# A modulated linear layer and a GRU over 256 steps: the step loops written out, and the biases of gates R and G copied into PSUM by ScalarE

## The diff under test

The loops over steps are written out in Python on every engine, so all step numbers and addresses are constants and no hardware loop is left. The bias products, and the splitting of the bias rows that they need, are gone. Instead TensorE sums the two biases of gates R and G once at the start into a column each, VectorE copies these out of PSUM, GpSimd spreads them over 128 columns, and ScalarE copies the wide biases into the gate banks of the next block in steps 4 to 7 of each block; the projections of R and G add onto them. The unread output block, the projection of the block of zeros and the zeroed ends of x1 are gone, and the two VectorE instructions that take gate Z's projection out of PSUM run in steps 8 and 9 instead of 10 and 11. Only the two rows of biases are loaded, in place of 96.

```diff
-    BODY = 4 * BLOCK
-    ITERS = T // BODY
...
-        bias_rows = sb("bias_rows", [96, 2, C])
-        ones = sb("ones", [96, BC], bf16)
+        bias_rows = sb("bias_rows", [2, 2, C])
+        ones = sb("ones", [2, 1])
+        gate_bias_cm = sb("gate_bias_cm", [P, 2, KC])
+        bias_wide = sb("bias_wide", [P, KC, 2, BC])
...
-            with sp.Fori(0, ITERS) as it:
-                for b in range(BODY // BLOCK):
-                    store(it * (BODY // BLOCK) + b, b % 2)
-            store(NB, 0)
-            sp.wait_ge(stored[0], 16 + 16 * (NB // 2))
-            sp.wait_ge(stored[1], 16 + 16 * (NB // 2 + 1))
+                sp.dma_start(out[:, :, (n + 1) * BC:(n + 2) * BC], result[:, n % 2, :, :]).then_inc(stored[n % 2], 16)
...
-            nc.gpsimd.memset(x1[:, :, 0:BC], 0.0)
-            nc.gpsimd.memset(hidden[:, :, BLOCK:SLOTS - 1, 2::3], 0.0)
-            nc.gpsimd.memset(x1[:, :, (1 + NB) * BC:], 0.0).then_inc(x1_ready, 1)
             pool.wait_ge(exponent_ready, 1)
             pool.wait_ge(d_sq_ready, 1)
             nc.gpsimd.tensor_tensor(d[:, :, :], d_sq[:, :, :], minus_half[:, :, :], ALU.pow).then_inc(d_ready, 1)
 
+            pool.wait_ge(bias_ready, 2)
+            for gate in range(2):
+                wide = nc.gpsimd.tensor_copy(bias_wide[:, :, gate, :],
+                                             gate_bias_cm[:, gate, :].unsqueeze(2).to_broadcast([P, KC, BC]))
+            wide.then_inc(wide_ready, 1)
+
             for i in range(GROUPS):
                 pool.wait_ge(lin_ready, i + 1)
                 for k in range(KC):
                     add = nc.gpsimd.tensor_tensor(
-                        x1[:, k, BC + i * GC:BC + (i + 1) * GC],
+                        x1[:, k, i * GC:(i + 1) * GC],
...
+            def seed_gate(parity, gate, k):
+
+                nc.scalar.activation(chunk_bank[parity][k][:, gate * BC:(gate + 1) * BC], bias_wide[:, k, gate, :],
+                                     ACT.Copy).then_inc(gates_seeded, 1)
+
+            act.wait_ge(wide_ready, 1)
+            act.wait_ge(lin_ready, 3)
+            for i in range(2 * KC):
+                seed_gate(0, i // KC, i % KC)
             act.wait_ge(z_seeded, 1)
 
-            with act.Fori(0, ITERS) as it:
-                for s in range(BODY):
-                    t = it * BODY + s
-                    p, j = s // BLOCK % 2, s % BLOCK
-                    for k in range(KC):
-                        act.wait_ge(pre_r[k], t + 1)
-                        nc.scalar.activation(r_gate[k], pre(p, R, k, j, j + 1),
-                                             ACT.Sigmoid).then_inc(r_ready[k], 1)
-                    act.wait_ge(pre_z, t + 1)
-                    nc.scalar.activation(scan_mul[:, :, 2::3], z_pre[:, :, :], ACT.Sigmoid, scale=-1.0)
-                    for k in range(KC):
-                        act.wait_ge(pre_g[k], t + 1)
-                        nc.scalar.activation(hidden[:, k, (s - 1) % SLOTS, 3:3 + PART:3], pre(p, G, k, j, j + 1),
-                                             ACT.Tanh).then_inc(g_ready[k], 1)
-                    seed_z((s + 1) // BLOCK % 2, (s + 1) % BLOCK)
+            for t in range(T):
+                p, j, n = t // BLOCK % 2, t % BLOCK, t // BLOCK
+                for k in range(KC):
+                    act.wait_ge(pre_r[k], t + 1)
+                    nc.scalar.activation(r_gate[k], pre(p, R, k, j, j + 1), ACT.Sigmoid).then_inc(r_ready[k], 1)
+                act.wait_ge(pre_z, t + 1)
+                nc.scalar.activation(scan_mul[:, :, 2::3], z_pre[:, :, :], ACT.Sigmoid, scale=-1.0)
+                for k in range(KC):
+                    act.wait_ge(pre_g[k], t + 1)
+                    nc.scalar.activation(hidden[:, k, (t - 1) % SLOTS, 3:3 + PART:3], pre(p, G, k, j, j + 1),
+                                         ACT.Tanh).then_inc(g_ready[k], 1)
+                if t + 1 < T:
+                    seed_z((t + 1) // BLOCK % 2, (t + 1) % BLOCK)
+                if n + 1 < NB and j in (4, 5, 6, 7):
+                    if j == 4:
+                        act.wait_ge(lin_ready, GROUPS)
+                    seed_gate(1 - p, (j - 4) // KC, j % KC)
...
-            dve.wait_ge(ld_bias, 16)
-            for group in (64, 32):
-                rows = bias_rows[group:group + 32, :, :]
-                own(nc.vector.tensor_tensor(rows, rows, high(rows), ALU.subtract))
             modulate(1)
             scale_x(3)
-            rows = bias_rows[64:96, :, :]
-            nc.vector.tensor_tensor(rows, rows, high(rows), ALU.subtract).then_inc(bias_ready, 1)
+            dve.wait_ge(bias_summed, 1)
+            nc.vector.tensor_copy(gate_bias_cm[:, :, :], z_rec_bank[:, KC * B:KC * B + 2 * KC]
+                                  .rearrange("p (g k) -> p g k", g=2)).then_inc(bias_ready, 1)
...
+                if n > 0 and j in (4, 5):
+                    finish(n - 1, j - 4)
+                if n + 1 < NB and j in (8, 9):
+                    if j == 8:
+                        dve.wait_ge(z_ready, n + 1)
+                    take_z(1 - p, j - 8)
...
-            def in_bias(parity, gate, m, steps):
-
-                return nc.tensor.matmul(pre(parity, gate, m, steps.start, steps.stop),
-                                        high(bias_rows[:, :, :])[:, gate // 2, m * P:(m + 1) * P],
-                                        ones[:, 0:(steps.stop - steps.start) * B], start=False, stop=True,
-                                        skip_group_check=True)
-
-            HALVES = (slice(0, BLOCK // 2), slice(BLOCK // 2, BLOCK))
-            BIAS_AT = dict(zip(range(8, BLOCK), [(gate, m, half) for m in range(KC) for gate in (R, G)
-                                                         for half in HALVES]))
-
-            def bulk(j, n, p):
-
+            def bulk(n, j):
+
+                p = n % 2
                 m, k = j % 4 // KC, j % KC
                 if j < 4:
-                    if j == 0:
-                        pe.wait_ge(ld_wout, 16)
-                    mm = out_tile(1 - p, m, k)
-                    if j == 3:
-                        mm.then_inc(y_ready, 1)
-                else:
+                    if n > 0:
+                        mm = out_tile(1 - p, m, k)
+                        if j == 3:
+                            mm.then_inc(y_ready, 1)
+                elif n + 1 < NB:
+                    if j == 8:
+                        pe.wait_ge(gates_seeded, 2 * KC * (n + 2))
                     if j == 4:
-                        pe.wait_ge(x1_ready, 1 + GROUPS)
+                        pe.wait_ge(x1_ready, 1 + (n + 1) * GROUPS // NB)
                     mm = in_tile(n + 1, 1 - p, (Z, R, G)[j // 4 - 1], m, k)
...
+            pe.wait_ge(ld_bias, 16)
+            pe.wait_ge(bias_ready, 1)
+            for gate in range(2):
+                for k in range(KC):
+                    at = KC * B + gate * KC + k
+                    mm = nc.tensor.matmul(z_rec_bank[:, at:at + 1], bias_rows[:, gate, k * P:(k + 1) * P], ones[:, :],
+                                          start=False, stop=True, skip_group_check=True)
+            mm.then_inc(bias_summed, 1)
...
             pe.wait_ge(lin_ready, 3)
-            pe.wait_ge(x1_ready, 2)
+            pe.wait_ge(x1_ready, 1)
             for gate in (Z, R, G):
                 if gate == R:
-                    pe.wait_ge(bias_ready, 1)
+                    pe.wait_ge(gates_seeded, 2 * KC)
                 for m in range(KC):
                     for k in range(KC):
                         mm = in_tile(0, 0, gate, m, k)
-                    if gate != Z:
-                        in_bias(0, gate, m, slice(0, BLOCK))
...
-            with pe.Fori(0, ITERS) as it:
-                for s in range(BODY):
-                    t = it * BODY + s
-                    p, j = s // BLOCK % 2, s % BLOCK
-                    n = it * (BODY // BLOCK) + s // BLOCK
-                    before = (s - 1) % SLOTS
-
-
-                    gate_products(R, t, p, j, lambda k, lo, hi: h_parts(k, before, lo, hi),
-                                  h_ready, g_ready[1], h_rest, h_rest2, pre_r)
-
-                    pe.wait_ge(z_seeded, t + 1)
-                    for m in range(KC):
-                        for k in range(KC):
-                            for wp in range(PARTS):
-                                mm = rec(z_rec_bank[:, m * Z_GROUPS * B:(m * Z_GROUPS + PARTS) * B], Z, m, k, wp,
-                                         h_parts(k, before, 0, PARTS), m == 0 and k == 0 and wp == 0)
-                    mm.then_inc(rec_z, 1)
-
-
-
-
-                    gate_products(G, t, p, j, rh_parts, rh_ready, r_ready[1], rh_rest, rh_rest2, pre_g)
-
-
-                    bulk(j, n, p)
-                    if j in BIAS_AT:
-                        in_bias(1 - p, *BIAS_AT[j])
+            for t in range(T):
+                p, j, n = t // BLOCK % 2, t % BLOCK, t // BLOCK
+                before = (t - 1) % SLOTS
```

(110 more changed lines are left out.)

## The program it belongs to

```python
    def _L0_cond_ref(Efou, y, weight):
        ys = y * scale                                    # scale = 256 ** -0.5
        d = jax.lax.rsqrt(jnp.einsum('bi,io->bo', ys * ys, weight * weight) + EPS)
        return jnp.einsum('bsi,io->bso', Efou * ys[:, None, :], weight) * d[:, None, :]

    def _L1_cond_ref(X, h0, Wxz, bxz, Whz, bhz, Wxr, bxr, Whr, bhr, Wxh, bxh, Whh, bhh, Whq, bhq):
        Xz = jnp.einsum('btc,hc->tbh', X, Wxz) + bxz
        Xr = jnp.einsum('btc,hc->tbh', X, Wxr) + bxr
        Xh = jnp.einsum('btc,hc->tbh', X, Wxh) + bxh

        def step(H, xs):
            xz, xr, xh = xs
            Z = jax.nn.sigmoid(xz + H @ Whz.T + bhz)
            R = jax.nn.sigmoid(xr + H @ Whr.T + bhr)
            H_tilda = jnp.tanh(xh + R * H @ Whh.T + bhh)
            H_new = Z * H + (1.0 - Z) * H_tilda
            return (H_new, H_new @ Whq.T + bhq)
        _, Ys = jax.lax.scan(step, h0, (Xz, Xr, Xh))
        return jnp.transpose(Ys, (1, 0, 2))

    x = x + _L0_cond_ref(x, cond_1024, L0_cond_weight)
    x = x + _L1_cond_ref(x, cond_1024, ...)               # h0 = cond_1024
```

## Baseline

| what | value |
|---|---|
| time, median of 3 | 682.16 us (681.14 to 682.66) |
| profiled execution: its own time, and its span in the trace | 683.9 us, 682.0 us |
| TensorE products (PE) busy | 649.7 us, 95% of the span, 16076 instructions |
| TensorE weight loads (PEld) busy | 612.8 us, 90% |
| VectorE (DVE) busy | 456.9 us, 67%, 3690 instructions |
| ScalarE (ACT) busy | 201.5 us, 30%, 1543 instructions |
| GpSimd (POOL) busy | 16.2 us, 2% |
| granted TensorE clock, 0 to 39 us, 41 us to the end | 1.00, 0.50 |
| chain that ended last, share of PE | 94% |

### Its profile

The page is one execution under the profiler, slowest core; times in us unless marked ns, Lnnn a source line. Parts: engine busy times, 40 slices in busy tenths (PEclk is TensorE's granted clock), DMA queues, the critical chain, the costliest instruction groups (busy, mean ns, idle before and its releaser), DMA issues.

```text
span 682.0 us, 38427 instructions
## 1 busy us (share of the span) xinstructions
PE 649.7 (95%) x16076; PEld 612.8 (90%) x16076; DVE 456.9 (67%) x3690; ACT 201.5 (30%) x1543; POOL 16.2 (2%) x17
## 2 busy tenths in 40 slices
PE   4799999999969999999979999999996999999998
PEld 2399999999969999999978999999996999999997
DVE  3966676767647676766756667676764767676675
ACT  2033333333323333333332333333332333333332
POOL 2510000000000000000000000000000000000000
PEclk9965555555555555555555555555555555555555
DMA  7000000000000000000000000000000000000000
GB/s 258 0 11 5 3 12 3 12 4 12 4 7 12 4 11 5 3 12 4 11 7 11 5 3 12 3 12 4 12 4 7 12 4 11 5 3 12 4 11 11
DMA packets 7026, 9.32 MB, mean 14 GB/s; under 512 B 848, under 2 KB 5200, under 8 KB 6832
## 3 DMA queue, kind: packets, MB, share of 16 engines
q1 hardware_dynamic: 6288, 6.17, 2.7%
q10 hardware_dynamic: 544, 0.46, 0.2%
HBM read 4.40 MB, written 2.23 MB: 10 GB/s over the span
## 4 chain that ended last, share of the span: by engine, by line
PE 94%; issue 3%; DVE 2%; DMA 1%; SPq 0%; DVEq 0%; ACT 0%
PE chunk_bank L486 51%; PE z_rec_bank L486 16%; PE chunk_bank L446 12%; PE y_bank L452 6%; PE z_bank L446 6%; DMA x<-x_cm 1%; PE chunk_bank L459 1%; DVE xs L319 1%; PE r_bank L439 1%; PE chunk_bank L439 1%; PE y_bank L439 0%; DVE lin L329 0%; DVE bias_rows L360 0%; DVE r_hidden L402 0%; SPq L202 0%
## 5 line engine op out<-in xcount | busy, mean ns | idle before, releaser
L486 PEld LDWEIGHTS chunk_bank<-hidden,w_part 128*128 128x128 bf16 x6144 | 198.4, 106 | 27.5 <-issue 10.6
L486 PE MATMUL chunk_bank<-hidden,w_part 128*128 128x8 bf16 x6144 | 210.6, 173 | 9.6 <-issue 9.6
L486 PE MATMUL chunk_bank<-r_hidden,w_part 128*128 128x8 bf16 x6144 | 206.3, 169 | 0.3 <-DVE r_hidden L402 0.3
L486 PEld LDWEIGHTS chunk_bank<-r_hidden,w_part 128*128 128x128 bf16 x6144 | 184.6, 105 | 8.1 <-DVE r_hidden L402 0.4
L486 PE MATMUL z_rec_bank<-hidden,w_part 128*128 128x24 bf16 x3072 | 148.7, 201 | 6.9 <-issue 6.9
L425 DVE TENSOR_TENSOR_SCAN hidden<-scan_mul,hidden 128x24 f32<-128x24 f32 x512 | 80.8, 199 | 75.7 <-ACT hidden L281 70.3
L486 PEld LDWEIGHTS z_rec_bank<-hidden,w_part 128*128 128x128 bf16 x3072 | 123.7, 111 | 7.2 <-issue 7.2
L398 DVE TENSOR_TENSOR r_hidden<-r_bank,hidden 128x8 f32<-128x8 f32 x256 | 42.6, 166 | 127.7 <-ACT r_bank L275 127.7
L278 ACT ACTIVATE scan_mul<-z_pre 128x16 f32<-128x16 f32 x256 | 57.1, 223 | 203.8 <-DVE z_pre L410 203.8
L275 ACT ACTIVATE r_bank<-chunk_bank 128x8 f32<-128x8 f32 x256 | 41.5, 162 | 233.5 <-PE chunk_bank L486 233.5
L446 PE MATMUL chunk_bank<-x,w_in 128*128 (+1 forms) x272 | 101.4, 479 | 0.0
(11 more groups left out here) (48 smaller groups left out, 304.6 us busy)
## 6 DMA issues: line engine op xcount, KB each, us to landing
out_cm<-result SPq DMA_DIRECT2D x17, 128.0 KB, 2.1
x<-x_cm SPq DMA_DIRECT2D x4, 512.0 KB, 9.9
w_rec<-w_rec_cm SPq DMA_DIRECT2D x1, 768.0 KB, 8.8
w_in<-w_in_cm SPq DMA_DIRECT2D x1, 768.0 KB, 9.9
w_mod<-w_mod_cm ACTq DMA_DIRECT2D x1, 256.0 KB, 3.1
w_out<-w_out_cm SPq DMA_DIRECT2D x1, 256.0 KB, 9.6
bias_rows<-gate_bias ACTq DMA_DIRECT2D x1, 192.0 KB, 3.2
cond<-cond_cm SPq DMA_DIRECT2D x1, 8.0 KB, 2.7
```

Source lines behind the costliest of these rows:

```text
L486: return nc.tensor.matmul(cols, w_part[wp][:, gate, k, m * P:(m + 1) * P], moving, start=first, stop=True, skip_group_check=True)
```

## On the chip

The edit saved 3.5% of the run time.

The changed kernel takes 658.38 us (657.43 to 658.71) against 682.08 us: the ratio is 0.9652 (0.9635 to 0.9668), 23.7 us less. The forecast was 655.7 us in a range of 651 to 662.

A forecast was written before the change was run, and what follows sets the result against it. The prediction took one chain of steps on TensorE, 95% busy, as the bound: 682.2 - 8.5 (bias products) - 16.5 (loop returns) - 1.0 (start) - 0.5 (pairs left out) = 655.7 us, range 651 to 662.

The forecast's parts named there:

- the stops are the three returns; all 16.5 us go: TensorE's waits with no releaser, 9.6 + 6.9 us, are the three returns to the loop's start; written out, 16.5 us go.
- the loads of ScalarE's table lie inside the stops: Three of four loads of ScalarE's table lie inside TensorE's stops at the loop's returns and go with them.
- a bias product costs 0.07 us of the path, 8.5 us in all: Between block products and gate R: 128 bias products at 0.07 us make 9.0 us, of which 8.5 us were counted.
- ScalarE's copies cost nothing: ScalarE's four bias copies per block fall where it is idle (30% busy), so they cost nothing.
- the start gives 1.0 us of the 2.3 us that TensorE waits for xs: At the start, VectorE's bias subtractions go, but GpSimd's broadcasts stand ahead of the sums x1: 1 us gained of 2.3.
- the 16 pairs left out give 0.5 us: First block's output products and last block's projections left out; tanh and scan take nearly as long: about 0.5 us gained.
- The strongest other way: Fetching the four times longer code stalls 5.5 us at every block, adding 66 us, near 740 us; slower got 0.03.

## Afterwards

### Why the prediction was right in its time, and where it was off

**The main cause is the written-out loops.** The kernel gained 23.7 us (682.1 to 658.4). With the loops alone written out, it gained 16.6 us (682.5 to 665.9, ratio 0.976 with an interval of 0.9743 to 0.9776). In the kernel before TensorE stood still at each of the three returns to the loop's start, once for about 3.3 us ahead of gate R and once for about 2.2 us ahead of gate Z, with no releaser in the profile. In the changed kernel not one such wait is left in 256 steps.

**Step: "the stops are the three returns; all 16.5 us go".** Right. By the starts of the steps the returns cost 5.8 + 5.9 + 5.6 = 17.3 us, a little over the 16.5 us of idle time. That they come with the return and not with the number of steps or the length of the code was shown by a body of 32 steps in place of 64: seven returns in place of three, 702.5 us, 20.0 / 4 = 5.0 us for each one more. The Trainium skill, on its page Runtime: NRT & Kernel Launch, in the section "Instruction fetch mechanics", says that code is fetched ahead in sequence only, and that a taken branch out of the fetched window forces a fetch before execution goes on. The traces agree: stops at each return, none in straight code of four times the length. The fetches show as well. TensorE's code, by its amount, is what comes in the 134 packets of 16 KB on one queue of the kernel before, one about every 5 us in straight code. At the first return a packet runs from 191.84 to 192.88 us, inside the first stop (191.14 to 194.47), and the next from 195.04 to 196.05, about the start of the second stop (195.28 to 197.47). At all ten returns, three here and seven with the body of 32 steps, both stops end 1.3 to 1.7 us after the end of such a packet. Why a return needs two of them is not shown.

**Step: "the loads of ScalarE's table lie inside the stops".** Right. In the kernel before ScalarE's load ended at 194.48 us, and its first sigmoid waited for TensorE until 195.21. It is a second layer, though: with only TensorE's loop written out the kernel gained 9.4 us (682.4 to 673.0), and 2.8 to 3.0 us of each return stayed, now ScalarE's return (2.48 us) and its table load (1.28 us). So TensorE's loop alone is not enough, and ScalarE's must go with it; what VectorE's return costs was not separated. The fourth load, in the kernel before beside the first block's projections (33.57 to 34.85 us), came to stand in step 0 of the changed kernel, which the prediction did not have.

**Step: "a bias product costs 0.07 us of the path, 8.5 us in all".** Right in its mechanism, 1.1 us too large. A block of 16 steps fell from 39.03 to 38.57 us: 0.46 / 8 = 0.058 us for each product, 7.4 us in 16 blocks. The gap between the pair of block products and gate R fell by the full 0.07 us (0.64 to 0.57), but gate R then takes 0.69 us to gate Z in place of 0.67.

**Step: "ScalarE's copies cost nothing".** Right: 64 copies of 272 ns, and no step with a copy is longer than 2.43 us.

**Step: "the start gives 1.0 us of the 2.3 us that TensorE waits for xs".** This one failed, in sign. The wait (for the scaled x, xs) did go, and not by the subtractions alone: two scalings of x took 1.28 us in place of 2.35, with no sums of GpSimd beside them any more. Gate R's first product came 2.8 us earlier (31.65 in place of 34.46), of which 1.3 us are an earlier arrival of x. But the second step started only 0.2 us earlier, and counted from the moment at which x had arrived it started 1.1 us later (29.33 us after the first scaling of x in place of 28.24; the four traces with the old start-up have 27.7 to 28.2, the three with the new one 28.5 to 29.3). What TensorE no longer waited for ahead of step 0 it waited for inside it, first before and then after the change:

```profile
36.32 0.56 PE L486 MATMUL chunk_bank<-r_hidden,w_part 128*128 128x8 bf16 x12 [0.27 <-DVE r_hidden L402]
```

```profile
34.20 0.46 PE L473 MATMUL chunk_bank<-r_hidden,w_part 128*128 128x8 bf16 x12 [1.32 <-DVE r_hidden L397]
34.96 0.20 PE L473 MATMUL chunk_bank<-r_hidden,w_part 128*128 128x8 bf16 x2 [0.31 <-DVE r_hidden L401]
36.18 0.48 PE L473 MATMUL chunk_bank<-r_hidden,w_part 128*128 128x8 bf16 x10 [1.01 <-DVE r_hidden L401]
```

The 1.3 us after the change stand behind ScalarE's table load (32.41 to 33.69 us), the other two behind held splits of VectorE.

The step took TensorE's wait for the end of the start-up. A second chain ended just behind it: GpSimd's sums x1 for all 256 steps ran until 36.24 us before and 36.10 after, and as long as they run VectorE's splits of the reset product stand (1.95 us for two that otherwise take 0.28). Before the change this cost TensorE 0.3 us, so there was little to win ahead of it. The change had put GpSimd's broadcasts of the biases in front of those sums: 2.2 us of work, and 11.9 us of idle time ahead of it, since they need a column that VectorE copies only at 23.89 us. The sums thus ended 28.4 us after the first scaling of x in place of 27.2.

Two runs showed it. With the biases read straight from their column and no broadcasts the sums ended at 33.15 us, step 0 fell from 5.43 to 3.71 us and the time to 656.9 us. With the table load moved out of step 0 the reset product came 1.3 us earlier and the split behind it still ended with the sums, at 658.8 us. The first of these kernels has the next limit in it: TensorE still waits 1.3 us behind the table load in step 0.

The Trainium skill, on its page SBUF — State Buffer, in the section "SBUF: two separate sides", has VectorE and GpSimd share a pair of ports under an exclusive lock, which a VectorE operation needs when it has two inputs in SBUF while the GpSimd operation reads SBUF. The traces agree: the splits, with both inputs in SBUF, are held, and the reset product just ahead of them, with one input in PSUM, takes its usual 0.16 us under the same sums. A hold can outlast the sum that runs: with the table loaded early one split stood from 32.83 to 36.13 us while three sums ended, at 33.67, 34.89 and 36.10.

**Step: "the 16 pairs left out give 0.5 us".** Right in kind. Steps without the pair take 2.38 us in place of 2.41, with TensorE waiting 0.41 us for the scan. The first block's rest and the last block give about 0.3 us beyond the bias products.

**The sum.** 17.3 (returns) + 7.4 (bias products) + 0.3 (pairs) - 1.1 (start) = 23.9 us, against 23.7 measured. The forecast had 16.5 + 8.5 + 0.5 + 1.0 = 26.5; it landed 2.7 us low. The start (2.1 us), the size of a bias product (1.1 us) and the pairs (0.2 us) were put too high, and the returns 0.8 us too low. That these partly cancel is luck.

**The strongest other way**, fetching that stalls at every block of straight code, did not happen: 14 blocks lie between 38.56 and 38.57 us.

**The halves are not independent.** The bias copies alone, with the loops kept, gained only 2.4 us (682.5 to 680.0, ratio 0.9965 with an interval of 0.9952 to 0.9977), though each block was shorter by the same 0.46 us. The returns had grown from 17.3 to 20.5 us, mostly by the first stop of each (4.2, 4.0 and 4.4 us in place of 3.3, 3.5 and 2.8). The code packet after which TensorE goes on took 2.0 to 2.3 us there, in place of 1.0 to 1.8, and ran beside another of the same queue, where in the kernel before they came one after the other. Another place of the return in the rhythm of the packets would fit; no run varied it, so the cause stays open. The whole change gains 4.7 us more than its halves apart (16.6 + 2.4 = 19.0 us): 3.2 are this growth, 0.3 the pairs that neither half leaves out, and the remaining 1.2 us were not traced.

### What to carry to other kernels

Where a profile has waits of the bounding engine put down to "issue", count them against the trips of the loop. Waits that come once for each return were worth their whole length here, and written-out code took them away, provided that the return of ScalarE, with its table load behind it, went too. Cost a product taken off a saturated engine by the distance between starts, and expect a little less, since what follows takes some of the gap back. When a start-up wait vanishes, ask what the first step needs from every engine, also from one whose work merely holds up another's, before booking it as a gain. And look at what a new instruction waits for: put in front of others on its engine, it delays them by that wait too.

### What was not expected of the hardware

- A return cost 5.6 to 5.9 us in two parts (about 3.2 us, then 24 products, then about 2.3 us) with a body of 64 steps, 5.3 us in the mean with one of 32, and 6.6 to 7.1 us with the bias copies and the loops kept.
- The 24 products of gate R go from start to start in 0.66 us at a granted clock of 1.00 (37.29 to 37.95 in the kernel before) and in 0.67 us at 0.50 (59.05 to 59.73): these products hardly feel which of its two levels (2.4 or 1.2 GHz) the clock has. A whole step with its pair takes 2.36 us at the first and 2.41 at the second.
- Two VectorE instructions of 128 x 8 elements, usually 0.28 us together, took up to 3.38 us beside GpSimd's sums. One of them was held for nearly all of it.
